# Normalising the rows of batches 4 to 7 on GpSimd in place of ScalarE

**Profile.** One profiled execution on the slowest core, in us unless ns is written; L12 is line 12 of the kernel. 1 busy time (PEld: TensorE's weight loads), 2 busy tenths in 40 slices (PEclk: granted clock), 3 DMA queues, 4 the chain that ended last, 5 costly groups with the idle time before them and its releaser, 6 DMA issues.

```text
span 1243.8 us, 20236 instructions
## 1 busy us (share of the span) xinstructions
PE 1098.3 (88%) x5953; PEld 872.4 (70%) x5954; DVE 680.0 (55%) x1400; ACT 572.7 (46%) x915; POOL 111.6 (9%) x222
## 2 busy tenths in 40 slices
PE   5888889898884714999999999999999999999995
PEld 5666355455451203888888999888999999988994
DVE  6935161554238053657656545767545644577864
ACT  1254978774876902433343333444333233344441
POOL 0000000122023061000100000100100100010101
PEclk9999999898897756999999999999999999999998
DMA  9730000101003042433423422534422522253430
GB/s 315 294 114 1 0 24 12 69 35 68 34 34 128 8 164 86 154 101 106 148 97 110 137 67 69 193 105 125 147 67 67 175 87 67 67 190 114 148 119 22
DMA packets 79500, 126.50 MB, mean 102 GB/s; under 512 B 7754, under 2 KB 40650, under 8 KB 79462
## 3 DMA queue, kind: packets, MB, share of 16 engines
q1 hardware_dynamic: 68422, 99.92, 24.2%
q0 software_dynamic: 8336, 26.01, 5.7%
q10 hardware_dynamic: 2704, 0.10, 0.2%
HBM read 91.62 MB, written 37.90 MB: 104 GB/s over the span
## 4 chain that ended last, share of the span: by engine, by line
PE 54%; issue 3%; DVE 2%; DMA 2%; ACT 0%; POOL 0%; DVEq 0%; ACTq 0%; POOLq 0%; SPq 0%
PE PS L1305 28%; PE PS L1354 25%; DMA xin<-dispatched 1%; PE PS L1293 1%; DVE hh L1000 1%; DVE y_out L1043 0%; DVE xl L1020 0%; ACT relu_out L616 0%; POOL out_dram L476 0%; DVE y_out L1030 0%; DMA dispatched<-x_all,slot_idx 0%; DVE w2l L991 0%; PE PS L1320 0%; DVE hx L1014 0%; POOL dispatched L465 0%
## 5 line engine op out<-in xcount | busy, mean ns | idle before, releaser
L616 ACT ACTIVATE relu_out<-PS,b1T 128x512 f32<-128x512 f32 (+1 forms) x256 | 137.7, 581 | 431.3 <-PE PS L1305 363.5
L555 ACT ACTIVATE h_ring<-featT,txtT 128x512 f32<-128x512 f32 x400 | 246.8, 708 | 45.4 <-PE PS L1234 39.7
L1305 PE MATMUL PS<-xh,w1h 128*128 (+2 forms) x704 | 234.9, 334 | 9.6 <-DVE xl L1020 5.5
L1305 PE MATMUL PS<-xh,w1l 128*128 (+2 forms) x704 | 233.9, 332 | 0.0
L1305 PE MATMUL PS<-xl,w1h 128*128 (+2 forms) x704 | 233.7, 332 | 0.0
L1000 DVE CAST hh<-relu_out 128x512 fp32r<-128x512 f32 x192 | 82.4, 429 | 250.2 <-ACT relu_out L616 250.2
L1354 PE MATMUL PS<-w2h,hh 128*128 128x512 f32 x506 | 203.0, 401 | 0.0
L1354 PE MATMUL PS<-w2l,hh 128*128 128x512 f32 x506 | 197.9, 391 | 0.0
L1354 PE MATMUL PS<-w2h,hl 128*128 128x512 f32 x506 | 197.6, 391 | 0.0
L1305 PEld LDWEIGHTS PS<-xh,w1h 128*128 128x128 f32 x704 | 133.3, 189 | 20.0 <-issue 12.9
L1305 PEld LDWEIGHTS PS<-xl,w1h 128*128 128x128 f32 x704 | 133.4, 190 | 6.6
(11 more groups left out here) (189 smaller groups left out, 1154.4 us busy)
## 6 DMA issues: line engine op xcount, KB each, us to landing
w1s<-in_L_ffn_w_dram SPq DMA_DIRECT2D x64, 512.0 KB, 4.3
w2s<-in_L_ffn_w_dram SPq DMA_DIRECT2D x64, 512.0 KB, 3.6
dispatched<-blank POOLq DMA_DIRECT2D x1, 10320.0 KB, 33.5
xin<-dispatched SPq DMA_DIRECT2D x7, 1290.0 KB, 7.7
x_all<-in_x_dram SPq DMA_DIRECT2D x8, 1024.0 KB, 16.3
out_dram<-x_all SPq DMA_DIRECT2D x8, 1024.0 KB, 4.2
b2wide<-in_L_ffn_b_dram SPq DMA_DIRECT2D x8, 256.0 KB, 8.4
xin<-dispatched SPq DMA_DIRECT2D x5, 258.0 KB, 3.8
```

The costliest lines, as they stand in the source:

```text
L555: ins = act.activation(h_ring[:, t, c, :], featT[bb % 2][:, c, :], ACT.Tanh, bias=txtT[:, c, bb, ds(g * G + t, 1)])
L616: ins = act.activation(relu_out[:, f, cols], src, ACT.Relu, bias=b1T[:, ds(j * QF + f, 1)])
L1305: ins = pe.matmul(dst, wt[k][:, c, f * P:(f + 1) * P], xt[:, ds(e % 2, 1), c, a:z].rearrange("p k n -> p (k n)"), start=(c == 0 and m == 0 ...
```

**Old kernel.**

| | us |
|---|---|
| median of 3 runs | 1245.26 |
| lowest to highest | 1243.75 to 1245.49 |
| profiled execution, its own time | 1245.48 |
| its span in the trace | 1243.8 |

**Task.**

```python
def _layernorm(x, axis=-1, eps=1e-05):
    m = jnp.mean(x, axis=axis, keepdims=True)
    v = jnp.var(x, axis=axis, keepdims=True)
    return (x - m) / jnp.sqrt(v + eps)

# _L0_xattn_ref(features=_layernorm(x), textual_features=ctx_1024, ...)
    txt_proj = jnp.einsum('btd,de->bte', textual_features, Ws)
    feat_proj = jnp.einsum('bfd,de->bfe', features, W)
    h = jnp.tanh(txt_proj[:, None, :, :] + feat_proj[:, :, None, :] + b[None, None, :, :][..., 0, :])
    rho = jnp.einsum('bftd,d->bft', h, w[:, 0])
    ...
    att = jax.nn.softmax(rho, axis=-1)
    txt_h = jnp.einsum('bft,btd->bfd', att, textual_features)
    w_s = jnp.tanh(jnp.einsum('bfd,od->bfo', txt_h, Wcw) + bcw)
    b_s = jnp.tanh(jnp.einsum('bfd,od->bfo', txt_h, Wcb) + bcb)
    return w_s * features + b_s
...
    x = x + _L0_xattn_ref(_layernorm(x, axis=-1), ...)
    x = x + _L0_ffn_ref(_layernorm(x, axis=-1), ...)
```

**Patch.** Batches 4 to 7 are normalised by GpSimd with a subtraction and a multiplication (x less the mean, times the reciprocal deviation), where ScalarE used a scale and a shift. Batches 4 and 5 come ahead of GpSimd's first dispatch, batch 6 behind the dispatch of batch 0, batch 7 behind that of batch 1. The wait for the transposes that free the `xn` buffer goes along. ScalarE keeps batches 2 and 3, VectorE batches 0 and 1.

```diff
@@ gpsimd
+            def normalise(n):
+
+                wait_apart(pool, s_lnx, 4)
+                pool.wait_ge(s_tfull, (n - 1) * DC)
+                for i in range(NI):
+                    ins = pool.tensor_scalar(xn[n % 2][:, i, :], x_all[:, n, i, 0:D],
+                                             mean_x[:, n, i:i + 1], rstd_x.bitcast(fp32)[:, n, i:i + 1],
+                                             ALU.subtract, ALU.mult)
+                ins.then_inc(s_xn, 1)
+
+            normalise(4)
+            normalise(5)
             for bb in range(B):
                 batch(bb)
+                if bb + 6 < B:
+                    normalise(bb + 6)
@@ scalar
                     gate_exp(B - 2)
-                if bb + 4 < B:
-                    act.wait_ge(s_tfull, (bb + 3) * DC)
-                    normalise(bb + 4)
                 if 1 <= bb < B - 1:
                     gate_tanh(bb - 1)
```

**Predicted.** The prediction took TensorE and VectorE's chain at the batch boundaries to bound the attention stage. Nothing gained, 0 to 2 us lost if VectorE is disturbed: 1245.26 + 0.5, about 1245.8 us, between 1242.5 and 1249.5.

**After the run.** Change in run time: +0.43%.

The kernel became slower: 1250.88 us (1249.54 to 1252.5, 6 runs) against 1245.53 us before, a ratio of 1.0043 with a 95% interval of 1.003 to 1.0056. The profiled execution took 1251.46 us, its span 1249.7 us.

A forecast was written before the change was run, and what follows sets the result against it.

The forecast's parts named there:

- Nothing to gain on ScalarE: Attention stage: taking sixteen passes, about 2.92 us a batch, from ScalarE gains nothing; waits for VectorE or TensorE absorb it.
- The price of a GpSimd pass: GpSimd, batches 4 to 7: 0.5 to 1.5 us a pass, 2 to 6 us a batch, estimated from a 0.53 us fill.
- GpSimd's work is off the path: After the first dispatch GpSimd idles 32.44 us; the seventh batch's transposes need not wait, and the eighth has similar room.
- 0 to 2 us lost if VectorE is disturbed: Loss term of the sum, for GpSimd's added passes disturbing VectorE; 0.5 us was added to 1245.26 us.
- The strongest way to the other side: After 227 us GpSimd's reads delay VectorE's two-input operations at two boundaries: up to 12 us, say 1251 us; slower: chance 0.18.

**Why the prediction was wrong.**

The main cause of the loss: on GpSimd, the passes of batches 6 and 7 run beside VectorE's chain of short operations between two key loops, stretch some of them from 0.15 to 0.17 us to 0.35 to 0.79 us, and TensorE, which waits for the copy behind that chain, waits 6.74 and 6.55 us at two boundaries instead of 4.58 and 4.59 us. That is 4.12 us of waiting, of which 3.7 us remain as lag (later work starts that much later than in the kernel before), against a loss of 5.35 us in the medians. With the passes of batches 6 and 7 started 10 to 12 us later, behind the chain, and all sixteen still on GpSimd, the kernel took 1246.79 us; added to the old kernel with nothing removed, the eight passes of batches 6 and 7 cost as much as the change (1252.31 us, ratio 1.0051, 1.0037 to 1.0064).

- **Nothing to gain on ScalarE: right.** The prediction said that the passes there are hidden behind waits for VectorE's gate inputs and for TensorE. After the change the wait for the gate inputs grew from 1.15 to 3.97 us, the 2.8 us that the passes had filled, and no group of tanh started earlier.
- **The price of a GpSimd pass: too low.** It was estimated at 0.5 to 1.5 us from a fill of 128x516 that took 0.53 us. A pass that subtracts and multiplies 128x512 numbers took 2.07 us, 8.3 us a batch. A fill that only writes bounded nothing here. The length cost no time by itself: passes just as long, started behind the chain, left the kernel at 1246.79 us. Whether shorter passes would have stretched the chain less was not tried.
- **GpSimd's work is off the path: the step that failed.** The sum had a term "0 to 2 us lost if VectorE is disturbed" and counted 0.5 us for it; it measured 2.16 and 1.96 us in TensorE's waits, 4.12 us together. The waits of 4.58 us that the prediction read in the trace meant that VectorE's chain had no slack there, so each delay of it was a delay of TensorE. The place was known; the term was sized too small, since each of the two boundaries alone took about its upper end, and then it was counted near its lower end.
- **The strongest way to the other side came true.** It was given as GpSimd's reads holding up VectorE's two-input operations after 227 us, at 1251 us, and measured 1250.88 us. The Trainium skill, "SBUF — State Buffer", section "Who interferes with whom", says that such an instruction contends with a GpSimd instruction that reads SBUF, and the trace agrees in kind: tensor-tensor operations took 0.62 and 0.69 us in place of 0.16 us, while operations that read PSUM kept their length: VectorE's copy took 0.68 us across the start of a late GpSimd pass, and four tensor-tensor operations with one input in PSUM took 2.47 us across the border of two passes at 229.5 us, both as without GpSimd. Two things did not go as the prediction had it there. Operations with one input were stretched too (the one that makes `rstd` from `rsq_v` took 0.71 us in place of 0.17 us). And that 1251 us came so close is in part luck: it was a guess below "up to 12 us" from passes of up to 1.5 us, while the passes took 2.07 us and lengthened each chain by only about 2 us. The chance of 0.18 for a slower kernel was too small for a stretch in which TensorE had no slack against VectorE.

What stays open is the rest of the loss. The two profiled spans differ by 5.9 us: 0.7 us of lag from before any moved pass, 3.7 us from the two waits, 0.9 us between 363 and 392 us, and 0.6 us behind that. The 0.9 us goes with the overlap and not with what ScalarE lost: the old kernel with the eight passes added shows it too, and in both TensorE's granted clock, in a stretch of 10 us just there, was 0.66 of full speed (a mix of its levels 1.2 and 2.4 GHz), against 0.83 in the other three kernels; the 32 matmuls of one step of the key loop there, behind idle times of 1.39 and about 1 us in every kernel, took 6.30 and 6.29 us in place of 5.11 us. Why the clock was lower is not shown.

The passes of batches 4 and 5, from 103 to 132 us, added no lag that a trace shows: it is 0.7 us at 80 us and 0.7 us at 189 us in the change, and it does not grow there either with only these two batches on GpSimd or with the later ones started behind the chain. Still the ratio was 1.0007 (0.9998 to 1.0016) with batches 6 and 7 back on ScalarE and 1.0011 (1.0002 to 1.002) with them behind the chain, so a loss of about 1 us is possible. In the profiled execution of the latter 1.5 us of lag came between 189 and 230 us, at a lower granted clock and away from any moved pass, as in the old kernel with the passes added, which had none until then; whether the medians owe their rest to this is not shown.

**What to carry to other kernels.**

Work moved to an idle engine is free only if it does not slow a third engine that is on the path: look at what VectorE does while GpSimd would run, and whether TensorE waits for the end of it. If it does, put a wait in GpSimd's stream, so that its pass starts when VectorE is reading PSUM or idle; here that one wait brought back about 4 of 5.4 us. And price a GpSimd pass by a pass that reads and computes, not by a fill.

**What the runs showed of the hardware.**

GpSimd's subtract-and-multiply of 128x512 float32 numbers took 2.07 us, beside 0.54 us on VectorE and 0.80 us on ScalarE, and it took the same whether VectorE was busy with its chain (8.28 us for four) or not (8.27 us): only VectorE paid.

VectorE was not held for a whole pass. GpSimd's passes in the first collision start at 227.43, 229.51, 231.57 and 233.64 us, as the profile places them; the stretched operations lie at 231.00 to 232.35 and, less evenly, at 232.66 to 234.41 us, around two of these borders, and the two-input operations at 232.28 and 232.46 us took 0.15 and 0.16 us in the middle of a pass. Where the last pass ended with none behind it, at 235.7 us, the operations took 0.16 us. In the second collision the chain started 0.2 us later against the passes, and in part other operations were stretched, again around the borders: an operation with one input at 277.23 us took 0.79 us in place of 0.17 us around the border at 277.88 us, and the operations from 278.70 to 279.34 us took 0.15 to 0.17 us. In these two collisions what counted was thus the place against the border and not the operation alone.

The Trainium skill, "SBUF — State Buffer", section "Who interferes with whom", says that the loser of the shared port pair fully blocks until the other's instruction is done; here two-input operations ran at their usual length inside a pass and the longest operation took 0.79 us beside passes of 2.07 us, so the measurement decides for a hold of part of a pass.
